# An adaLN block with gated linear attention and a routed feed-forward network: the preparation of the gates reordered, ranks moved to another PSUM bank, values loaded singly

### What is the reference?

```python
mod = (silu(c) @ wmod).reshape(8, 6, 1, 128)          # c: 8 x 128
sa, ca, ga, sb, cb, gb = (mod[:, k] for k in range(6))
ga = (2 * (ga >= 0) - 1) * maximum(abs(ga), 0.25)      # gb likewise
h = layernorm(x) * (1 + ca) + sa                       # x: 8 x 256 x 128, f32
# attention: q, k, v = h @ Wq, h @ Wk, h @ Wv (64 wide), g = sigmoid(h @ Wg + bg)
# S_t = decay * S_(t-1) + (g k)_t (g v)_t^T ; y_t = q_t S_t ; out = y @ Wo + bo
x = x + ga * attention(h)
h = layernorm(x) * (1 + cb) + sb
# feed-forward: a shared SwiGLU (256 wide) and, for each of the 2048 rows,
# the one of 8 experts with the highest logit, its input scaled by sigmoid(logit)
x = x + gb * (shared(h) + experts[argmax(h @ gate_w.T)](h * sigmoid(max_logit)))
```

### Which lines change?

The first two batches' gates are no longer multiplied out across all partitions and clamped there: the gates are clamped once, on 8 partitions, TensorE spreads the first gate of all eight batches over the partitions by products with columns of the identity, and ScalarE copies them out, four batches at a time. One of three broadcasts through HBM goes. Filler products fall from ten calls to four. The decay powers are made later. From the third batch on, reciprocal roots of the first normalisation are taken for two batches at once. Ranks and totals move from the router's bank 4 to the scores' bank 3. Late visits load two register values first, and then one per visit, in place of six at a time. The lists of all engines are reordered throughout.

```diff
-            sp.dma_start(gate_rows.rearrange("h b d -> b h d"), grow[:].rearrange("b (h d) -> b h d", h=3)).then_inc(grow_out, 16)
+            sp.dma_start(gate_rows.rearrange("h b d -> b h d"), grow[:, D:3 * D].rearrange("b (h d) -> b h d", h=2)
+                         ).then_inc(grow_out, 16)
             sp.wait_ge(grow_out, 16)
-            for h, (whole, landed) in enumerate(((ga_all, ga_in), (gb_all, gb_all_in), (gabo, gabo_in))):
+            for h, (whole, landed) in enumerate(((gb_all, gb_all_in), (gabo, gabo_in))):
                 sp.dma_start(whole[:].rearrange("p b d -> p (b d)"),
                              gate_rows[h].rearrange("b d -> (b d)").partition_broadcast(P)).then_inc(landed, 16)
...
             def rstd1_of(b):
-                lo, hi = b * TPB, (b + 1) * TPB
-                pool.wait_ge(ve1_ready, b + 1)
+                n = 1 if b < 2 else 2
+                lo, hi = b * TPB, (b + n) * TPB
+                pool.wait_ge(ve1_ready, b + 1 if b < 2 else b // 2 + 2)
                 nc.gpsimd.tensor_tensor(rstd1[:, lo:hi], ve1[:, lo:hi], mhalf[:, lo:hi], ALU.pow).then_inc(rstd1_ready, 1)
 
             wv = wvog[:].rearrange("p (b n) -> p b n", b=B)
 
+            def gate_column():
+                pool.wait_ge(mod_in, 16)
+                nc.gpsimd.tensor_copy(wv[:, :, D], wg_col.to_broadcast([P, B])).then_inc(wg_ready, 1)
+
             def weights(b):
-                if b < 2:
-                    pool.wait_ge(ga_ready, 1)
-                    ga = ga_first[:, b, :]
-                else:
-                    pool.wait_ge(ga_in, 16)
-                    ga = ga_all[:, b, :]
-                nc.gpsimd.tensor_tensor(wv[:, b, 0:D], ga, wvo[:], ALU.mult).then_inc(wvog_ready, 1)
+                if b == 0:
+                    pool.wait_ge(merge_ready, 1)
+                pool.wait_ge(ga_ready, 1 + b // 4)
+                nc.gpsimd.tensor_tensor(wv[:, b, 0:D], ga_all[:, b, :], wvo[:], ALU.mult).then_inc(wvog_ready, 1)
+
+            def router_weights():
+                pool.wait_ge(mod_in, 16)
+                nc.gpsimd.tensor_copy(ident_gate[:, 0:P], ident[:, 0:P])
+                nc.gpsimd.tensor_copy(ident_gate[:, P:P + E], gate_w).then_inc(id_gate_ready, 1)
+
+            def first_bias():
+                pool.wait_ge(ga_ready, 1)
+                pool.wait_ge(row_in, 16)
+                nc.gpsimd.tensor_tensor(gabo_first[:], ga_all[:, 0:2, :], rowb[:, 0:D].unsqueeze(1).to_broadcast([P, 2, D]),
+                                        ALU.mult).then_inc(gabo_ready, 1)
...
+            gate_column()
+            router_weights()
+            rstd1_of(1)
+            first_bias()
             weights(0)
-            rstd1_of(1)
-            weights(1)
-            nc.gpsimd.tensor_copy(ident_gate[:, 0:P], ident[:, 0:P])
-            nc.gpsimd.tensor_copy(ident_gate[:, P:P + E], gate_w).then_inc(id_gate_ready, 1)
-            pool.wait_ge(ga_ready, 1)
-            pool.wait_ge(row_in, 16)
-            nc.gpsimd.tensor_tensor(gabo_first[:], ga_first[:], rowb[:, 0:D].unsqueeze(1).to_broadcast([P, 2, D]), ALU.mult
-                                    ).then_inc(gabo_ready, 1)
             residual(0)
             rstd1_of(2)
-            rstd1_of(3)
             residual(1)
-            rstd1_of(4)
-            rstd1_of(5)
-            rstd1_of(6)
+            weights(1)
...
+            def ga_out(h):
+                act.wait_ge(spread_done, h + 1)
+                nc.scalar.copy(ga_all[:, 4 * h:4 * h + 4, :].rearrange("p b d -> p (b d)"), bank[5 + h][:]
+                               ).then_inc(ga_ready, 1)
...
-                if v >= NE and (v - NE) % 6 == 0:
-                    ups.update(zip(range(v, NV), load_up_at(v, min(v + 6, NV))))
+                    ups.update(zip((v, v + 1), load_up_at(v, v + 2)))
                 if v >= RING:
                     act.wait_ge(gate_up_done, v - RING + 1)
                 nc.scalar.copy(w_now[v % RING][:], wgu[:, ds(ups[v], 2 * F)]).then_inc(w_ready, 1)
+                if NE <= v < NV - 2:
+                    ups[v + 2], = load_up_at(v + 2, v + 3)
...
+            merge_out()
+            bias_out()
             h_out(0)
+            ga_out(0)
+            ga_out(1)
...
+                n = 1 if b < 2 else 2
+                dve.wait_ge(mv1_step, b + n)
+                lo, hi = b * TPB, (b + n) * TPB
                 nc.vector.tensor_scalar(ve1[:, lo:hi], mv1[:, lo:hi, 1], EPS, None, ALU.add).then_inc(ve1_ready, 1)
...
+            def clamp(step):
+
+                raw = bank[7][0:B, 0:2 * D]
+                if step == 0:
+                    dve.wait_ge(mod_done, 1)
+                    nc.vector.tensor_scalar(sign_r[:], raw, 0.0, 0.5, ALU.is_ge, ALU.subtract)
+                    nc.vector.tensor_scalar(neg_r[:], raw, -2.0, None, ALU.mult).then_inc(clamp_step, 1)
+                elif step == 1:
+                    dve.wait_ge(clamp_step, 1)
+                    nc.vector.scalar_tensor_tensor(out=abs_r[:], in0=raw, scalar=2.0, in1=neg_r[:], op0=ALU.mult, op1=ALU.max
+                                                   ).then_inc(clamp_step, 1)
+                elif step == 2:
+                    dve.wait_ge(clamp_step, 2)
+                    nc.vector.scalar_tensor_tensor(out=grow[:, 0:2 * D], in0=abs_r[:], scalar=0.5, in1=sign_r[:],
+                                                   op0=ALU.max, op1=ALU.mult).then_inc(grow_ready, 1)
+                else:
+                    dve.wait_ge(row_in, 16)
+                    dve.wait_ge(grow_ready, 1)
+                    nc.vector.tensor_tensor(grow[:, 2 * D:3 * D], grow[:, 0:D], rowb[0:B, 0:D], ALU.mult
+                                            ).then_inc(grow_ready, 1)
+
+            def decays(step):
+                if step == 0:
+                    dve.wait_ge(sig_ready, 1)
+                    nc.vector.tensor_scalar(decay[:], dtanh[:], (DECAY_MAX - DECAY_MIN) / 2, (DECAY_MAX + DECAY_MIN) / 2,
+                                            ALU.mult, ALU.add).then_inc(decay_step, 1)
+                elif step == 1:
+                    dve.wait_ge(const_ready, 1)
+                    dve.wait_ge(decay_step, 1)
+                    nc.vector.tensor_tensor_scan(decay_pow[:, 0:2 * P], decay[:].to_broadcast([P, 2 * P]), ident[:], 0.0,
+                                                 ALU.mult, ALU.add).then_inc(decay_step, 1)
+                else:
+                    dve.wait_ge(decay_step, 2)
+                    nc.vector.tensor_copy(decay_pow[:, 2 * P:3 * P], decay_pow[:, 0:P]).then_inc(decay_ready, 1)
...
-                nc.vector.tensor_tensor(place[:, lo:hi, :], bank[4][:, RANK:RANK + TPB * E].rearrange("p (t e) -> p t e", t=TPB),
+                nc.vector.tensor_tensor(place[:, lo:hi, :], bank[3][:, RANK:RANK + TPB * E].rearrange("p (t e) -> p t e", t=TPB),
...
-            dve.wait_ge(sig_ready, 1)
-            chain(nc.vector.tensor_scalar(decay[:], dtanh[:], (DECAY_MAX - DECAY_MIN) / 2, (DECAY_MAX + DECAY_MIN) / 2,
-                                          ALU.mult, ALU.add))
-            dve.wait_ge(const_ready, 1)
-            chain(nc.vector.tensor_tensor_scan(decay_pow[:, 0:2 * P], decay[:].to_broadcast([P, 2 * P]), ident[:], 0.0,
-                                               ALU.mult, ALU.add))
-            nc.vector.tensor_copy(decay_pow[:, 2 * P:3 * P], decay_pow[:, 0:P])
-            norm1(0)
-            dve.wait_ge(ga_done, 1)
-            clamped(ga_first[:].rearrange("p b d -> p (b d)"), bank[7][:, 0:2 * D], neg_f[:], abs_f[:], sign_f[:]
-                    ).then_inc(ga_ready, 1)
-            modulation_out(0)
-            stats1(1)
-            moments1(1)
-            var1(1)
-            dve.wait_ge(mod_done, 1)
-            clamped(grow[:, 0:2 * D], bank[5][0:B, 0:2 * D], neg_r[:], abs_r[:], sign_r[:]).then_inc(grow_ready, 1)
-            dve.wait_ge(row_in, 16)
-            dve.wait_ge(grow_ready, 1)
-            nc.vector.tensor_tensor(grow[:, 2 * D:3 * D], grow[:, 0:D], rowb[0:B, 0:D], ALU.mult).then_inc(grow_ready, 1)
-            modulation_out(1)
...
+            stats1(0)
+            moments1(0)
+            var1(0)
+            clamp(0)
+            norm1(0)
+            clamp(1)
+            stats1(1)
+            clamp(2)
+            modulation_out(0)
+            clamp(3)
+            modulation_out(1)
+            moments1(1)
+            decays(0)
+            var1(1)
+            decays(1)
             stats1(2)
+            decays(2)
...
-            pe.wait_ge(const_step, 1)
-            busy(8)
-            pe.wait_ge(mod_gate_in, 16)
-            pe.wait_ge(silu_ready, 1)
-            for b in range(2):
-                done = nc.tensor.matmul(bank[7][:, b * D:(b + 1) * D], siluc[:, b:b + 1].to_broadcast([P, P]), wmod[:, 0:D],
-                                        start=True, stop=True)
-            done.then_inc(ga_done, 1)
```

(246 more changed lines are left out.)

339 lines of the change are left out of this document (145 added, 194 removed).

### What did one profiled run look like?

How to read it: one execution, slowest core, us unless ns; L and a number is a source line. 1 busy time by engine, 2 the same in 40 slices (tenths; PEclk the granted TensorE clock), 3 DMA queues, 4 the chain that set the end, 5 groups by cost and what they waited for, 6 DMA issues and landing times.

```text
span 116.0 us, 2628 instructions
## 1 busy us (share of the span) xinstructions
PE 98.2 (85%) x683; PEld 87.8 (76%) x683; DVE 81.9 (71%) x366; ACT 60.7 (52%) x172; POOL 64.0 (55%) x106
## 2 busy tenths in 40 slices
PE   6999197889999999999997757789899899999600
PEld 5768186779988999989895646589879899989500
DVE  0349997998999979788989589745655665657700
ACT  1311155578775367956825754276676766752100
POOL 7701992899732367645625536046663655566660
PEclk9999959999999999999999999999999999999995
DMA  2894049699999033123210297188889501010100
GB/s 73 188 306 137 1 125 355 210 303 363 361 418 396 20 137 143 61 75 136 71 71 29 107 288 259 68 227 238 257 243 280 182 28 33 23 29 26 45 1 0
DMA packets 12031, 18.31 MB, mean 158 GB/s; under 512 B 1546, under 2 KB 10021, under 8 KB 11761
## 3 DMA queue, kind: packets, MB, share of 16 engines
q1 hardware_dynamic: 9888, 13.73, 36.4%
q0 software_dynamic: 1760, 4.21, 10.2%
q10 hardware_dynamic: 368, 0.20, 1.1%
HBM read 11.29 MB, written 6.25 MB: 151 GB/s over the span
## 4 chain that ended last, share of the span: by engine, by line
PE 67%; DVE 12%; issue 5%; DMA 5%; ACT 4%; ACTq 3%; POOLq 1%; POOL 0%; DVEq 0%
PE bank L1484 15%; PE bank L1505 10%; PE bank L1452 6%; PE bank L1431 5%; PE bank L1439 5%; DMA rowb<-row 5%; PE bank L1338 4%; PE bank L1343 3%; PE bank L1352 3%; PE bank L1395 3%; PE bank L1472 2%; PE bank L1365 2%; ACTq L562 2%; PE bank L1366 2%; PE bank L1367 2%
## 5 line engine op out<-in xcount | busy, mean ns | idle before, releaser
L1484 PE MATMUL bank<-xt,w_now 128*128 128x128 f32 x184 | 24.5, 276 | 0.4 <-ACT xt L587 0.4
L377 POOL DMA_INDIRECT table<-pay,pos x16 | 16.0, 999 | 15.3 <-DVE pos L890 11.2
L394 POOL DMA_INDIRECT out<-yg,number x18 | 17.6, 977 | 11.0 <-issue 7.5
L1484 PEld LDWEIGHTS bank<-xt,w_now 128*128 128x128 f32 x184 | 22.4, 192 | 0.7 <-issue 0.6
L1029 DVE TENSOR_TENSOR acte<-bank,sge 128x256 f32<-128x256 f32 x23 | 9.8, 424 | 11.4 <-PE bank L1505 6.6
L580 ACT COPY w_now<-wgu 128x512 f32 x23 | 14.0, 616 | 5.6 <-PE bank L1484 4.1
L1505 PE MATMUL bank<-wdn,acte 128*128 x92 | 14.9, 284 | 1.9 <-issue 1.0
L593 ACT ACTIVATE sge<-bank 128x256 f32<-128x256 f32 x23 | 8.8, 384 | 11.7 <-PE bank L1484 11.7
L1505 PEld LDWEIGHTS bank<-wdn,acte 128*128 128x128 f32 x92 | 12.1, 191 | 3.3 <-issue 3.2
L1452 PE MATMUL bank<-wdn,acts 128*128 128x128 f32 x64 | 8.8, 280 | 1.1 <-DVE acts L898 1.1
L1452 PEld LDWEIGHTS bank<-wdn,acts 128*128 128x128 f32 x64 | 8.0, 191 | 2.0 <-DVE acts L898 1.5
(11 more groups left out here) (172 smaller groups left out, 226.4 us busy)
## 6 DMA issues: line engine op xcount, KB each, us to landing
win<-table SPq DMA_DIRECT2D x23, 192.5 KB, 3.0
wgu<-w_gu SPq DMA_DIRECT2D x1, 2048.0 KB, 14.2
table<-fill SPq DMA_DIRECT2D x1, 1540.0 KB, 9.9
pay<-gb_all SPq DMA_DIRECT2D x2, 512.0 KB, 4.3
wdn<-w_down SPq DMA_DIRECT2D x1, 1024.0 KB, 15.1
x_all<-x SPq DMA_DIRECT2D x3, 256.0 KB, 6.0
ga_all<-gate_rows SPq DMA_DIRECT2D x1, 512.0 KB, 4.0
gb_all<-gate_rows SPq DMA_DIRECT2D x1, 512.0 KB, 4.8
```

The lines of the kernel that those rows point to most:

```text
L377: nc.gpsimd.indirect_dma_start(table, bass.IndirectOffsetOnAxis(pos[:, t:t + 1], 0), pay[:, t, lo:hi], None, element_offset=lo).then_inc(s ...
L394: nc.gpsimd.indirect_dma_start(out_rows, bass.IndirectOffsetOnAxis(at, 0), yg[:, v, :], None, bounds_check=NT * P - 1, oob_is_err=False).t ...
L1484: done = nc.tensor.matmul(bank[1 + v % 2][:, n * P:(n + 1) * P], w_now[k][:, n * P:(n + 1) * P], xt[:, k * P:(k + 1) * P], start=True, sto ...
```

### What were the times without the change?

| | us |
|---|---|
| median of 3 runs | 119.61 |
| lowest, highest | 117.98, 120.24 |
| profiled execution, its own time | 117.72 |
| its span | 116.0 |
| busy: PE, weight loads of PE | 98.2, 87.8 |
| busy: DVE, POOL, ACT | 81.9, 64.0, 60.7 |

### Faster or slower?

The changed kernel took 114.66 us (median of 4 runs, 114.32 to 114.94) against 119.47 us before (median of 4, 117.98 to 120.24). The changed kernel is faster by 3.6%. In the experiments the kernel before took 118.5 us by that measure: the median of seven executions (117.7 to 119.2) on the one chip, a single one on the other, where six more took 120.4 to 121.4.

What follows compares the result with a forecast made beforehand. The prediction saw the start waiting on preparation, then a nearly gapless TensorE stream to 61. Gains of 2.5 + 0.5 + 0.7 + 0.8 made 4.5 us, of which 4 were kept: 115.6 us, between 112.5 and 118.6.

Steps and rivals of the forecast that it cites:

- four terms: Whole kernel: gains of 2.5 (start), 0.5 (14 to 24), 0.7 (61 to 74) and 0.8 us (visits), sum 4.5, 4 kept.
- its 0.5: Stretch from 14 to 24, the only slack seen before 61: 0.5 us counted as gained.
- its 0.7: Stretch from 61 to 74, TensorE idle 3.55 us of 13: 0.7 us counted as gained.
- The preparation, forecast 2 to 3 us: Start-up: first projection's second half starts near 12.5 instead of near 15.2, gaining 2 to 3 us.
- four spreading products of 1.2 us: Before the first projection: TensorE's four products spreading the gates, estimated at 1.2 us as two old gate products took 0.61.
- the halved filler: Start of TensorE's stream: less filler should bring the gate product to about 5, from 7.65.
- The middle is nearly gapless, so the earlier start carries through.: TensorE's stream up to 61: nearly gapless, little work removed, so the earlier start should carry through.
- Its bound of 1.7 us for that slack: Stretch from 14 to 24: 1.0 us idle and granted clock 0.83, together with full speed worth at most 1.7 us.
- the removed wait on ScalarE: Between 61 and 74: ranks in the scores' bank no longer wait for ScalarE's scaled rows; part of the 0.7 us.
- The single loads, forecast 0.8 us: Visits: a block of values held ScalarE 1.13 us and TensorE 0.36; single loads spread this, gaining 0.8 us.
- The feared cost of a load behind each down product: Visits: unhidden loads after some sixteen down products cost 5.8 us, time about 121.4; slower by over 2% had chance 0.07.

### Why the forecast time held, and which of its steps did not

The main cause of the gain, 118.5 or 119.5 us down to 114.7, is two parts of the change that earn more together than apart: the gates' preparation, which lets the first projection start 2.1 us earlier (11.83 for 13.98), and the reordered lists, which carry that start through. With the preparation alone the kernel took 117.6, a gain of 0.9 us (its interval reaches from 0 to 2.6). With everything but the preparation it took 117.2, a gain of 1.3. Together they gained 3.8 against the same 118.5, 1.6 more than the sum; with such intervals the 1.6 is rough. Taken out of the changed kernel, either part costs 2.5 us (the lists with the single loads left in). The single loads belong to everything but the preparation; putting the blocks back in the changed kernel cost 1.3 us.

The forecast was 4 us off 119.6, the sum of four terms. It came close, but not because its terms were right: the middle earned more than its 0.5, and the stretch between the middle and the visits nothing of its 0.7. That these offset each other is luck.

**The preparation, forecast 2 to 3 us.** The size was right for the changed kernel: put back, the old preparation cost 2.5 us, and the second half of the first projection came 2.1 us earlier (12.85 for 14.96). Two terms inside were not right. The forecast counted four spreading products of 1.2 us before the first projection; the list has all eight ahead of it, and they ran mostly at TensorE's lower clock, so they took 3.53. And it took the halved filler for a reason of the gain. With the old filler of eight calls the kernel took about the same, 114.1 and 114.95 us. In a trace of it (of an execution of 116.17 us) the gate product started at 7.73 in place of 5.01, the clock stayed up so that the spreading took 2.05, and the first projection was only 1.0 us later. And with the old preparation in the changed kernel an earlier gate product did not help: it ran 1.1 us earlier than before, and the first projection, which waited 3.48 us for VectorE, came at the same 14.0. So the path to the first projection went through VectorE. That the single clamp on eight rows, in place of two clamps in a row, shortened it, with the decay powers moved behind, agrees with this; neither was tried alone.

**"The middle is nearly gapless, so the earlier start carries through."** It carried through in the changed kernel: the fourth projection came 2.9 us earlier, the last shared down product 4.1. But the reason given for it failed. The forecast read the stretch from 24 on, and took the ten microseconds between the first and the fourth projection for 0.5 us of slack. (Its bound of 1.7 us for that slack is the clock's part alone; with the 1.0 us of idle time it is 2.7.) With the new preparation and the old lists, the first projection came 2.7 us earlier than before and the fourth only 0.7: the start-up took 12.9 us where it had taken 10.9. TensorE's granted clock was 0.50 in the whole stretch from 14 to 18, its lower level of 1.2 GHz, and it idled for 0.65 us there, waiting for ScalarE. In the changed kernel, whose list has the first attention product ahead of the second projection, the clock was 0.81 in that stretch and the start-up took 10.2 us. Part of this difference is the execution and not the list. A kernel with the changed kernel's start-up had a clock of 0.54 from 14 to 18 and took 10.8 us; one with the start-up of the kernel before, old preparation and all, stayed at 0.50 from 14 to 24 and took 13.2. Over all traces the start-up took 10.2 to 11.3 us with the new lists and 10.9 to 13.4 with the old ones, whatever the preparation. So the old lists are open to a loss of some 2 us there that the new ones did not show, and how much of it the new preparation calls forth is not settled. Nor is which of the two, waiting or clock, begins the loss: no run held the clock through the start-up.

The Trainium skill, in "TensorE: Matmul & The Clock Gate", Part 1 (the HAM clock gate), has the engine at 1.2 or 2.4 GHz according to how busy it has been. The trace agrees as to the two levels: two projection passes took 1.22 us at one and 0.70 at the other. As to busyness these traces are less plain: with the new preparation, single loads and the old lists the granted clock was 0.50 from 10 to 22, with TensorE busy for 11.35 of the 12 us.

**The middle, forecast 0.5 us of slack.** It earned more. From the fourth projection to the last shared down product, all at full clock, every kernel with the new lists took 40.7 to 40.9 us, and those with the old lists 42.1 to 42.3 (43.4 with the ranks moved too). TensorE had been idle for only 0.5 us of the 21 from 24 to 45 before, but for 1.6 of these 42.1 us, most of it near their end (0.90 us before the last down product, 0.32 after); in the changed kernel for 0.8 of 40.8. So 0.8 of the 1.3 us is idle time that the forecast did not look at. The lists, the ranks' bank and the paired roots changed together in these kernels, and which of them did it was not tried. With the start-up, this part of the change was worth 2.5 us (117.1 without it, 114.5 and 114.6 with it on the same chip).

**The ranks' bank, counted in the 0.7 us between 61 and 74.** The forecast took the removed wait on ScalarE for a gain. The wait of 0.53 us before the last rank did go, and a wait of 0.47 us on VectorE before the last total stands in its place. Moved alone, the ranks made the middle 1.3 us longer (43.4 for 42.1), with a new wait of 0.7 us of a rank on the reading of the scores and one of 0.6 us of a score product on the reading of the ranks. That kernel took 122.5 us, against 118.5 to 121.4 for the kernel before on that chip. Whether the move helps within the new lists was not tried. The stretch itself earned nothing: the last shared down product came 4.1 us earlier, the first gate_up only 2.9. The changed kernel waited for the first windows there (3.45 us in the chain). Its clock fell from 67 to 70 too, so that eight passes took 2.01 us and not 0.89. Even in the other kernels with the new lists the gap between the two products was 3.1 to 3.2 us, where it had been 2.9.

**The single loads, forecast 0.8 us.** The mechanism was right: the block held ScalarE's sequencer for 1.22 us with an activation due behind it, and in the changed kernel's chain no such hold stands. The size is less sure. With the blocks of six put back the changed kernel took 116.0 us, 1.3 more. With the old lists and the new preparation, single loads gained 0.5 us (117.1 for 117.6, on two chips). In the traces with the old lists the visits took 39.2 and 39.5 us with the blocks and 37.1 with single loads; with the new lists and single loads they took 38.5 to 40.1. The feared cost of a load behind each down product did not appear: in the changed kernel TensorE stood nowhere idle without a releaser ahead of a down product, where before it had done so for 1.0 us in three places.

**The end.** In the changed kernel's chain the late windows stood with 4.06 us, and were issued only 1.4 us earlier than before, although the early ones were 3.7 earlier. Bringing them 2.2 us closer by an edit of VectorE's list left the time at 114.61. A wait in the chain is not yet a price.

### What carries over to other kernels?

An earlier start is worth what the next stage can take up: look at the first few turns of the pipeline, not at its steady part, and expect a list tuned for one start to waste another. Test such parts both ways, added to the old kernel and taken out of the new one; here the two numbers were 0.9 and 2.5 us for the same edit. Before reading a difference of two traces as the edit's, look at another execution of the same lists: here one stretch took 10.9 us in one and 13.2 in another. And removing filler ahead of short products can be paid back in clock, product by product, so time both.

### What was not expected of the hardware?

TensorE's clock stayed at its lower level for long after the new preparation: in the changed kernel it was 0.50 from 10 to 14 though the engine was busy for all 4.00 of these microseconds, and in the kernel with the new preparation and single loads but the old lists it was 0.50 from 10 to 22. Before the clock fell, between 8.5 and 9, the engine of the changed kernel had idled 0.77 us and done two transposing passes, the modulation products and the first spreading passes. The kernel with filler of eight, busy longer at the start, was at 0.99 from 10 to 14, and then at 0.58 from 14 to 18, busy for 3.78 of these 4 us. A stretch at the lower level between 8 and 24 stands in every one of the ten traces, each time at another place or of another length.
